# Warm-up products spread over the last arrivals of the image, in a two-layer image kernel on eight cores

## The chip, the cores and the metric

The kernel runs on the 8 cores of one Trainium2 chip. Each core takes one image of a batch of eight and runs the same program; no data goes between the cores. The metric is the device time in microseconds of the slowest core. Cores 0 to 3 are on one die, cores 4 to 7 on the other.

## The reference, cut to what matters

Each image `x` has 256 channels and 128 x 128 pixels. Both layers begin with a group norm over 32 groups of 8 channels, so no product of the first layer can be finished before the mean and the variance of the whole image are known.

```
g = v.reshape(B_, G, C_ // G, H_, W_)                       # _gn: G = 32
m = mean(g, axis=(2, 3, 4)); s = var(g, axis=(2, 3, 4))
x = x + linear_attention(_gn(x), qkv_w, conv_w, conv_b, gamma, beta)   # 4 heads of 32
x = x + conv1x1(_gn(x), w_conv + squeeze_excite(pooled))
```

The first layer projects the normed image to queries, keys and values, takes a softmax of the queries over the head's channels and of the keys over all pixels, forms the 32 x 32 context of each head, applies it to the queries, projects back to 256 channels and norms the result. The second layer is a 1 x 1 convolution whose weights are corrected by a small network on the pooled image.

## The kernel before, in words

**Tiling.** The 16384 pixels are 32 chunks of T = 512 (NCH = 32), and the 256 channels are two halves of 128 partitions (NH = 2). The whole image stays in SBUF as `x_sb`. Projections and most other large products are f32, cut into a high and a low part.

**Stages.** First the image arrives and its statistics are taken. Then comes pass one over the chunks: projection to queries and keys (L724 for chunk 0, L740 for the others), running maximum of the keys (transposes L748 and L752), the sum over pixels (L768). After it come small products (L824 and on), the mixing back to 256 channels (L854), and the second layer (L952), whose chunks are stored as they are done.

**The load of the image.** SyncE issues the loads in order: twelve pairs of chunks (0 to 23), then the single chunks 24 to 28 (17 entries of `pieces`, each with its semaphore `x_in[n]`, L282 to L284), then the chunks 29 to 31 (`LATE`) by halves, with the semaphores `x_late[c, h]` (L285 to L287). So `x_in[-4]`, `x_in[-3]`, `x_in[-2]` and `x_in[-1]` stand for chunks 25, 26, 27 and 28. All of them are issued ahead of time and arrive in that order; SyncE itself waits for the two halves of chunk 31 (L313) before it loads the tokens of pass one.

**The statistics.** VectorE waits for each piece and takes the statistics of 512 elements at a time (L992). The second halves of chunks 22 to 27 are summed by ScalarE instead (L518, L520), two chunks at a time, and folded in by GpSimd (L398 to L403). After chunk 25 VectorE aggregates the chunks 0 to 21 (L998), scales the mean and the second moment (L1000, L1001), and signals `xmost_ready`. Then it goes on with chunks 26 to 28 (L992) and the late half chunks (L1005), aggregates the rest (L1009) and signals `xstat_ready`.

**TensorE in this stretch.** A product with the matrix `group` averages over the 8 channels of a group. It is made in two parts that accumulate: L699 with the mean of most chunks, behind `xmost_ready`, and L705 with the mean of the rest, behind `xstat_ready`. VectorE then forms the deviation (L1012), the negative mean (L1014) and the variance (L1019), L709 averages the variance, ScalarE takes the root (L530, L532) and scales the weights (L536), VectorE makes their low parts (L1028), and the first projection (L724) starts. An engine's queue is worked in the order in which the program lists it.

**Warm-up products.** `warm(n)` (L693 to L696) issues n products of the identity with itself, 128 columns each, into a bank of PSUM that nobody reads at that time. They carry no data. An f32 product appears in the trace as two records. In the stretch before L705 there are two runs, nine products behind chunk 28 and three behind the first half of chunk 31; four more stand behind L705 and three behind L709.

Of the kernel before, what the change touches and what calls it, by code (L numbers as in the profile page):

```python
# [26 lines left out]
def block_program(nc, x, x_tok, qkv_t, conv_t, vecs_in, w1_t, se1_t, se_w, out):  # L27
# [23 lines left out]
    NCH = x.shape[0]  # L51
    NH = x.shape[2]
# [8 lines left out]
    LATE = range(NCH - 3, NCH)  # L61
# [5 lines left out]
    with ctx:  # L67
# [3 lines left out]
        def sem(name):  # L71
            return ctx.enter_context(nc.semaphore(name))
# [131 lines left out]
        x_in = [sem(f"x_in{n}") for n in range(len(pieces))]  # L204
        x_late = {(c, h): sem(f"x_late{c}_{h}") for c in LATE for h in range(NH)}
# [480 lines left out]
        def _(pe):  # L686
# [6 lines left out]
            def warm(n, dst=PS[:, 0, :]):  # L693

                for _ in range(n):
                    mm(dst[:, 0:P], ident[:, :], ident[:, :], start=True, stop=True)  # L696

            pe.wait_ge(xmost_ready, 1)
            mm(ps_gmean, group[:, :], CC, start=True, stop=False)  # L699
            pe.wait_ge(x_in[-1], 16)  # L700
            warm(9)
            pe.wait_ge(x_late[NCH - 1, 0], 16)
            warm(3)
            pe.wait_ge(xstat_ready, 1)
            mm(ps_gmean, group[:, :], mv[:, 1, :, 0], start=False, stop=True).then_inc(xmean_ps, 1)  # L705
            warm(4)
# [531 lines left out]
```

## Time and profile before

| | us |
|---|---|
| Median of 3 runs | 418.13 (416.65 to 419.01) |
| Profiled execution, its own time | 419.02 |
| Span of its slowest core (core 0) | 417.3 |
| Span of its fastest core (core 7) | 406.4 |
| TensorE busy on core 0 | 359.7 (86%) |
| VectorE busy | 308.1 (74%) |
| ScalarE busy | 244.9 (59%) |
| GpSimd busy | 207.5 (50%) |

The span goes from the first to the last instruction of a core; the profiled execution's own time is 1.7 us longer. The names of engines in the rows are PE (TensorE's products), PEld (its weight loads), DVE (VectorE), ACT (ScalarE), POOL (GpSimd) and SP (SyncE). A busy share is an average over stages: in the first 50 us TensorE does nearly nothing, and after that it is busy almost without a break.

### The profile page before, as it was taken

The page shows a single profiled execution, that of the slowest core. Times are in us where ns is not written, and L with a number is a line of the kernel's source. Part 1 is how long each engine was busy: PE and PEld are TensorE (multiplying, and loading weights), DVE is VectorE, ACT ScalarE, POOL GpSimd, SP SyncE. Part 2 cuts the span into 40 slices and gives each one's busy share as a digit, 9 for nine tenths or more (in the row PEclk, how much of TensorE's full clock was granted, in tenths as well). Part 3 has the DMA queues.
Part 4 walks back from the last instruction along what each step waited for, and adds up shares of the span by engine and source line. Part 5 has one row for each costly group of instructions (what it writes and reads, how often), then busy time and mean ns, then how long its engine had stood idle before and what let it go on. Part 6 is the DMA issues. An engine that isn't in the chain of part 4 may idle for free.

```text
span 417.3 us, 6154 instructions; the slowest of 8 cores (406.4 to 417.3 us)
## 1 busy us (share of the span) xinstructions
PE 359.7 (86%) x2123; PEld 318.5 (76%) x2123; DVE 308.1 (74%) x547; ACT 244.9 (59%) x464; POOL 207.5 (50%) x186
## 2 busy tenths in 40 slices
PE   0000089999999999999999998999999999999997
PEld 0000078999999999999999987888887888888886
DVE  3777677888888888888888875776763767666665
ACT  1000616877787777877788755888773434344441
POOL 2000013866655566566655647998933434343441
PEclk9999978999999999999999999888889889898989
DMA  7999965333444334443444359787700534353435
GB/s 204 324 337 337 325 219 144 126 107 125 150 152 138 107 136 151 149 122 115 149 151 150 110 156 295 223 277 154 202 0 2 200 154 201 151 203 151 201 152 201
DMA packets 36942, 72.50 MB, mean 174 GB/s; under 512 B 2608, under 2 KB 19376, under 8 KB 36656
## 3 DMA queue, kind: packets, MB, share of 16 engines
q1 hardware_dynamic: 36912, 72.12, 52.5%
q8 instruction: 17, 0.28, 0.3%
q14 instruction: 13, 0.11, 0.1%
HBM read 47.47 MB, written 25.69 MB: 175 GB/s over the span
## 4 chain that ended last, share of the span: by engine, by line
PE 84%; SPq 9%; DMA 4%; DVE 2%; issue 0%; ACT 0%; DVEq 0%
PE PS L952 23%; PE PS L740 20%; PE PS L768 14%; PE PS L854 12%; SPq L283 7%; DMA x_sb<-x 4%; PE PS L776 3%; PE PS L759 3%; PE PS L696 2%; PE PS L748 2%; SPq L287 1%; PE PS L724 1%; PE PS L752 1%; PE PS L929 1%; DVE bn L1005 1%
## 5 line engine op out<-in xcount | busy, mean ns | idle before, releaser
L740 PE MATMUL PS<-wqk,xhl 128*128 128x256 f32 x744 | 100.5, 290 | 0.0
L740 PEld LDWEIGHTS PS<-wqk,xhl 128*128 128x128 f32 x744 | 93.6, 189 | 1.6
L952 PE MATMUL PS<-xhl,ws 128*128 128x512 f32 (+1 forms) x378 | 93.1, 413 | 0.0
L952 PEld LDWEIGHTS PS<-xhl,ws 128*128 128x128 f32 x378 | 77.2, 206 | 15.7
L493 POOL TENSOR_TENSOR xhl<-x_sb,xhl 128x512 fp32r<-128x512 f32 x32 | 41.5, 1299 | 61.8 <-ACT xhl L674 54.0
L674 ACT ACTIVATE xhl<-x_sb 128x512 fp32r<-128x512 f32 x62 | 39.0, 632 | 53.5 <-PE PS L952 53.5
L1195 DVE SCALAR_TENSOR_TENSOR x_sb<-PS,sm,x_sb 128x512 f32<-128x512 f32 (+1 forms) x65 | 47.5, 743 | 27.7 <-PE PS L952 26.9
L768 PE MATMUL PS<-xt,work 128*128 128x258 f32 x256 | 64.9, 383 | 0.3 <-ACT work L546 0.3
L411 POOL TENSOR_TENSOR work<-work,bn 128x512 f32<-128x512 f32 x32 | 33.6, 1050 | 60.0 <-DVE bn L1074 60.0
L525 ACT ACTIVATE xhl<-x_sb,sm 128x512 fp32r<-128x512 f32 x63 | 44.8, 715 | 16.0 <-PE PS L740 7.2
L768 PEld LDWEIGHTS PS<-xt,work 128*128 128x128 f32 x256 | 43.6, 189 | 6.8 <-ACT work L546 0.7
L1151 DVE SCALAR_TENSOR_TENSOR x_sb<-PS,sm,x_sb 128x2048 f32<-128x2048 f32 (+2 forms) x21 | 38.2, 1841 | 10.9 <-PE PS L854 10.6
L422 POOL TENSOR_TENSOR xhl<-work,xhl 128x512 fp32r<-128x512 f32 x30 | 38.2, 1274 | 15.5 <-ACT xhl L525 15.3
L699 PE MATMUL PS<-sm,group 128*128 128x2 f32 x2 | 0.6, 348 | 49.6 <-DVE sm L1001 49.6
L992 DVE BATCH_NORM_STATS2 bn<-x_sb 128x6 f32<-128x512 f32 x52 | 32.5, 682 | 12.9 <-DMA x_sb<-x 12.9
L416 POOL TENSOR_TENSOR qhl<-work,qhl 128x512 fp32r<-128x512 f32 x31 | 39.7, 1281 | 1.5 <-ACT qhl L563 1.5
L699 PEld LDWEIGHTS PS<-sm,group 128*128 128x128 f32 x2 | 0.5, 310 | 49.5 <-issue 49.5
L1057 DVE TENSOR_TENSOR work<-PS,gram 128x512 f32<-128x512 f32 x32 | 22.1, 692 | 15.3 <-ACT gram L577 15.1
L1034 DVE TENSOR_REDUCE ctxm<-PS 128x128 f32<-128x512 f32 x32 | 22.0, 687 | 13.6 <-PE PS L740 11.7
L518 ACT ACTIVATE work<-x_sb 128x1024 bf16<-128x1024 f32 x3 | 3.2, 1057 | 39.7 <-DMA x_sb<-x 39.7
L546 ACT ACTIVATE work<-work 128x512 f32<-128x512 f32 x32 | 20.3, 634 | 8.0 <-DVE work L1057 8.0
L971 DVE SCALAR_TENSOR_TENSOR xhl<-x_sb,sm,xhl 128x512 fp32r<-128x512 f32 x33 | 24.6, 751 | 0.1
(218 smaller groups left out, 624.5 us busy)
## 6 DMA issues: line engine op xcount, KB each, us to landing
xt<-x_tok SPq DMA_DIRECT2D x32, 512.0 KB, 4.1
x<-x_sb SPq DMA_DIRECT2D x31, 512.0 KB, 2.6
x_sb<-x SPq DMA_DIRECT2D x12, 1024.0 KB, 21.6
q_dram<-work SPq DMA_DIRECT2D x30, 256.0 KB, 2.9
work<-q_dram SPq DMA_DIRECT2D x8, 512.0 KB, 6.5
xt<-q_dram SPq DMA_DIRECT2D x6, 512.0 KB, 6.2
x_sb<-x SPq DMA_DIRECT2D x5, 512.0 KB, 19.9
work<-se_w SPq DMA_DIRECT2D x4, 512.0 KB, 5.4
```

The lines of the kernel that those rows point to most:

```text
L411: gp.tensor_tensor(q4, q4, qinv[:, u, :].rearrange("p (t e) -> p t e", e=HEADS)[:, :, :, None] .to_broadcast([P, NT, HEADS, DH]), ALU.mult ...
L416: gp.tensor_tensor(qhl_tok[:, g % 2, :, 1, :], q_tok[:, g % 2, :, :], qhl_tok[:, g % 2, :, 0, :].bitcast(F32), ALU.subtract).then_inc(ql_r ...
L422: gp.tensor_tensor(xhl[:, g % 2, 1, 1, :], x_mid[:, g % 2, :], xhl[:, g % 2, 0, 1, :].bitcast(F32), ALU.subtract).then_inc(xl_ready, 1)
L493: gp.tensor_tensor(xhl[:, b, 1, h, :], x_sb[:, n, h, :], xhl[:, b, 0, h, :].bitcast(F32), ALU.subtract).then_inc(x1l_pool, 1)
L525: sc.activation(xhl[:, g % 2, 0, h, :], x_sb[:, g, h, :], ACT.Identity, bias=NM[:, h:h + 1]).then_inc(xh_ready, 1)
L674: sc.activation(xhl[:, n % 2, 0, h, :], x_sb[:, n, h, :], ACT.Copy).then_inc(x1h_ready, 1)
L740: last = mm(ps_qk[g % 2][:, t, :], xhl[:, g % 2, b, h, t * P:(t + 1) * P], wqk[:, a, h, :], start=(n == 0), stop=(n == len(PARTS) * NH - 1))
L768: last = mm(ps_S[g], e_tok[:, g % 2, t, :], xt_v[:, g % 2, t, :], start=(t == 0), stop=(t == NT - 1))
L854: last = mm(mixed_banks(2 * n + c, 1, h)[:, 0, :], MThl[:, a, h * P:(h + 1) * P], q_pairs[n][:, c, b, :], start=(m == 0), stop=(m == len(P ...
L952: last = mm(final(n, o, cols), WS[:, a, h, o * P:(o + 1) * P], parts[:, b, h, cols], start=(h == halves[0] and m == 0), stop=(h == halves[ ...
L1151: v_.scalar_tensor_tensor(x_sb[:, c:c + size, h, :], mixed_banks(c, size, h), A[:, h:h + 1], x_sb[:, c:c + size, h, :], ALU.mult, ALU.add) ...
L1195: v_.scalar_tensor_tensor(x_sb[:, n, o, cols], final(n, o, cols), DD[:, o:o + 1], x_sb[:, n, o, cols], ALU.add, ALU.add).then_inc(ring_use ...
```

## The change

The two old runs ahead of L705 are replaced by ten short ones and a last run without a wait. The first three new runs have five products each, behind chunks 25, 26 and 27; then three behind chunk 28, three behind each of the six half chunks of 29 to 31, and four more with no wait of their own. What is behind L705 stays.

```diff
             pe.wait_ge(xmost_ready, 1)
             mm(ps_gmean, group[:, :], CC, start=True, stop=False)
+            for n in (-4, -3, -2):
+                pe.wait_ge(x_in[n], 16)
+                warm(5)
             pe.wait_ge(x_in[-1], 16)
-            warm(9)
-            pe.wait_ge(x_late[NCH - 1, 0], 16)
             warm(3)
+            for c in LATE:
+                for h in range(NH):
+                    pe.wait_ge(x_late[c, h], 16)
+                    warm(3)
+            warm(4)
             pe.wait_ge(xstat_ready, 1)
             mm(ps_gmean, group[:, :], mv[:, 1, :, 0], start=False, stop=True).then_inc(xmean_ps, 1)
             warm(4)
```

## Rows read from the trace of the kernel before

**Rows 1.** The cores: span and mean granted clock, cores 0 and 3.
```profile
core 0: 417.3 us, clock 0.943
...
core 3: 414.7 us, clock 0.951
```

**Rows 2.** The page's chain that ended last, core 0, by engine.
```profile
PE 84%; SPq 9%; DMA 4%; DVE 2%; issue 0%; ACT 0%; DVEq 0%
```

**Rows 3.** The chain by time, core 0: start us, us, what.
```profile
37.68 17.04 DMA x_sb<-x
...
54.74 2.59 DVE bn L1005 x4
...
57.40 0.72 DVE mv L1009 x2
```

**Rows 4.** TensorE's timeline, core 0: start us, us, line, form, records, idle before, releaser.
```profile
49.57 0.56 PE L699 MATMUL PS<-sm,group 128*128 128x2 f32 x2 [49.57 <-DVE sm L1001]
51.72 3.60 PE L696 MATMUL PS<-ident 128*128 128x128 f32 x18 [1.59 <-DMA x_sb<-x]
56.01 0.94 PE L696 MATMUL PS<-ident 128*128 128x128 f32 x6 [0.69 <-DMA x_sb<-x]
58.16 0.59 PE L705 MATMUL PS<-mv,group 128*128 128x2 f32 x2 [1.22 <-DVE mv L1009]
58.61 2.05 PE L696 MATMUL PS<-ident 128*128 128x128 f32 x8
...
68.41 1.68 PE L740 MATMUL PS<-wqk,xhl 128*128 128x256 f32 x12
```

**Rows 5.** Windows: stretch, busy by engine, granted clock, DMA; core 0 twice, then core 3.
```profile
51.50:55.50 4.00, 3.60 (x18) 3.42 (x18) 3.23 (x6) 0.82 (x2) 1.03 (x5) 1.00 0.96 316
58.00:59.00 1.00, 0.83 (x4) 0.84 (x5) 0.32 (x3) 0.00 (x0) 0.00 (x0) 0.50 0.16 31
58.00:59.00 1.00, 1.00 (x11) 0.92 (x9) 0.79 (x4) 0.72 (x1) 0.00 (x0) 1.00 1.07 374
```

**Rows 6.** TensorE's timeline, core 2.
```profile
51.06 4.21 PE L696 MATMUL PS<-ident 128*128 128x128 f32 x18 [1.43 <-DMA x_sb<-x]
55.96 1.65 PE L696 MATMUL PS<-ident 128*128 128x128 f32 x6 [0.69 <-DMA x_sb<-x]
```

**Rows 7.** TensorE's timeline, core 3.
```profile
48.42 0.56 PE L699 MATMUL PS<-sm,group 128*128 128x2 f32 x2 [48.42 <-DVE sm L1001]
50.56 4.21 PE L696 MATMUL PS<-ident 128*128 128x128 f32 x18 [1.58 <-DMA x_sb<-x]
55.17 1.31 PE L696 MATMUL PS<-ident 128*128 128x128 f32 x6 [0.40 <-DMA x_sb<-x]
57.34 0.38 PE L705 MATMUL PS<-mv,group 128*128 128x2 f32 x2 [0.86 <-DVE mv L1009]
57.59 1.14 PE L696 MATMUL PS<-ident 128*128 128x128 f32 x8
...
59.08 0.91 PE L696 MATMUL PS<-ident 128*128 128x128 f32 x6
...
64.27 0.33 PE L748 MATMUL PS<-ident,ctxm 128*128 128x128 f32 x1
64.36 0.96 PE L740 MATMUL PS<-wqk,xhl 128*128 128x256 f32 x6
...
65.29 1.68 PE L740 MATMUL PS<-wqk,xhl 128*128 128x256 f32 x12
```

**Rows 8.** TensorE's timeline at the end of pass one, core 0, then core 3.
```profile
252.58 0.41 PE L824 MATMUL PS<-ident,spare 128*128 128x128 f32 x2 [0.67 <-DVE spare L1080]
249.50 0.41 PE L824 MATMUL PS<-ident,spare 128*128 128x128 f32 x2 [0.67 <-DVE spare L1080]
```

**Rows 9.** Timelines of VectorE and, last row, of ScalarE, core 0.
```profile
46.57 0.69 DVE L992 BATCH_NORM_STATS2 bn<-x_sb 128x6 f32<-128x512 f32 x1 [0.64 <-DMA x_sb<-x]
...
51.70 1.29 DVE L992 BATCH_NORM_STATS2 bn<-x_sb 128x6 f32<-128x512 f32 x2 [1.02 <-DMA x_sb<-x]
52.90 1.27 DVE L1005 BATCH_NORM_STATS2 bn<-x_sb 128x6 f32<-128x512 f32 x2
50.04 1.06 ACT L518 ACTIVATE work<-x_sb 128x1024 bf16<-128x1024 f32 x1 [1.13 <-DMA x_sb<-x]
```

**Rows 10.** Windows, core 0.
```profile
120.00:160.00 40.00, 40.00 (x291) 37.50 (x290) 32.99 (x69) 32.34 (x70) 23.96 (x21) 1.00 0.42 139
360.00:400.00 40.00, 40.00 (x161) 33.13 (x160) 27.91 (x41) 16.76 (x27) 17.73 (x14) 0.87 0.43 173
```

## The prediction

> **What bounds the kernel now.** I read the spans of the cores first: core 0 sets the time with 417.3 us, core 3 of the same die ends at 414.7 [rows 1]. The chain of work that ended last is TensorE for 84% [rows 2]: from the first projection on, what comes late on TensorE ends late. The change lies ahead of that, where the image has just arrived, so the question is which wait ends last there. The chain by time says it [rows 3]: DMA until 54.72, then the last four statistics on VectorE (L1005), then their aggregation (L1009, which starts at 57.40), and only then TensorE. The order of TensorE's own work is in its timeline [rows 4]: the first group-mean product (L699) at 49.57, nine warm-up products (18 records, since each f32 product is recorded as two) from 51.72, three from 56.01, then the second group-mean product (L705) at 58.16, the moment the aggregation is there. In front of L705 TensorE is idle (1.22 us behind VectorE): the warm-ups of before are wholly hidden. L705 is the critical instruction: it sits behind every warm-up in an in-order queue.
>
> The clock is the other thing to see. Core 0 was granted 0.50, the 1.2 GHz level, in 58 to 59 us, while core 3 had 1.00, the 2.4 GHz level, in the same stretch [rows 5]. The row of 51.5 to 55.5 us also says 1.00, but the pace contradicts it: 18 warm-up records took 4.21 us on core 2 [rows 6]. Two paces follow. Slow: 4.21 us for 18 records less 2.05 us for 8 [rows 4, 6] is 2.16 us for 10, 0.216 us a record. Fast: on core 3 eight records took 1.14 us and six 0.91 [rows 7], 0.115 a record. A product of two records is thus 0.43 us slow and 0.23 us fast.
>
> When did the clock rise in the kernel before? On core 0 the 18 records took 3.60 us, 0.61 less than all slow; at 0.10 saved a record, six were fast, so it rose about 2.8 us into the run, near 54.5 us. It was lost again by 58, after the gaps. Core 3's eighteen took the full 4.21 and its next six took 1.31 [rows 7], between core 2's 1.65 and core 0's 0.94: it rose about 5.4 us after its first product, and kept the level. So the clock is won 2.8 to 5.4 us after the first product, and before L705 it can be lost again.
>
> **What being fast is worth.** From L705 to the twelve projections behind L752 core 0 needs 68.41 - 58.16 = 10.25 us, core 3 65.29 - 57.34 = 7.95 [rows 4, 7]: 2.30 us. It isn't lost later: at L824, the end of the first pass, core 0 stands at 252.58 (194.42 behind its L705) and core 3 at 249.50 (192.16 behind) [rows 8], 2.26 us.
>
> **The change part by part.** It removes two runs (9 and 3 products) and puts in 5+5+5 behind chunks 25, 26 and 27, 3 behind chunk 28, 3 behind each of six half chunks, and 4 more: 15 + 3 + 18 + 4 = 40 products in front of L705, where 12 stood. Nothing else moves; no DMA is issued by TensorE, and SP, which waits for the same arrivals, isn't touched.
>
> The new waits are meant to space the products out, but what stands before them in the queue is L699, which waits for VectorE's sums of the first chunks and starts at 49.57. By then chunk 25 is in: its statistic is the one at 46.57, ahead of these sums [rows 9]. Chunks 26 and 27 are in at 50.04 at the latest, where ScalarE starts on the pair [rows 9]. So 15 products start as one block right behind L699. The gap from L705 to the products behind it is 0.45 us [rows 4], so the block starts at 49.57 + 0.45 = 50.02. Fifteen slow products last 6.4 us, to 56.4. In that time chunk 28 (statistic at 51.70) and the half chunks of the statistics that start at 52.90 are there. The first half of the last chunk is in by 56.01, where it released the three old products [rows 4], and the second by 56.7, since four L1005 run without a pause from 54.74 to 57.33 [rows 3, 9]; in the new order their products are due only at 59.0 and 59.7. So from the 16th product on no wait holds: the 40 are one uninterrupted run, and L705 stands behind it.
>
> Its length: I let the clock rise at the same moment as before on core 0, 54.5, which is 4.5 us of continuous products: 4.5 / 0.43 = 10.5 products slow, 29.5 left at 0.23 = 6.8 us, end 61.3. L705 moves from 58.16 to 61.3, +3.1 us. The bounds: rise after 2.8 us gives 6.5 slow and 33.5 fast, end 50.02 + 2.8 + 7.7 = 60.5, +2.4; rise after 5.4 us gives 12.6 slow and 27.4 fast, end 61.7, +3.6. A satisfied wait between two runs may cost nothing or as much as the longer first step of a run does; this trace shows no such wait. Below, zero. The nearest row is the change over from the transposition L748, at 64.27, to the projections behind it, at 64.36 [rows 7]: 0.09 us, so at most 0.1 for each of nine waits, 0.9 us in sum. I take zero, since the queue is full and these semaphores were set long before. Nor is the value below zero: a wait doesn't shorten a product.
>
> Against it stands the gain: with an unbroken run up to L705, core 0 goes through the following chain at the fast pace and gets back 2.30 us. The net on core 0 is 3.1 - 2.3 = +0.8 us, with ends 2.4 - 2.3 = +0.1 and 3.6 + 0.9 - 2.3 = +2.2. The span of 417.3 becomes 418.1, and the profiled execution's 419.02 becomes 419.8. The median of the runs shown is 418.13, 0.9 below that execution; added to it the change gives **418.9 us**. Core 3, already fast, loses without a gain: its L699 begins at 48.42 [rows 7], the same 4.5 + 6.8 us behind 48.87 end at 60.2, +2.8 on 57.34, so 414.7 becomes 417.5, under core 0's 418.1. The slowest core stays one that was slow in this stretch.
>
> The cover: 12 old products cost nothing because VectorE's aggregation ends at 58.1 in any case. In the new kernel that cover is used up at 58.1, and 61.3 - 58.16 is what sticks out.
>
> **The rivals.**
> (a) The fast clock isn't kept or isn't in force on the core that ends last: the delay is paid and the gain isn't. Place: L705 to L752 on the slowest core; price: +3.1 without the 2.3, so 421.2, slower. For it: core 0 had reached the fast pace at 54.5 and lost it by 58. Against: it lost it over 2.3 us of gaps between the runs, and core 3, with 1.14 us of products between short waits, kept it. It decides as soon as more than 1 us of the 2.3 is missing.
> (b) The products never reach the fast pace ahead of L705, as core 2 hardly did: 40 x 0.43 = 17.2 us, end 67.2, +9.1, so 427.2. Against: core 2 had gaps too.
> (c) The rise comes almost with the first product (L699 and an early phase help): 40 x 0.23 = 9.2 us, end 59.2, +1.1, less 2.3 = -1.2, so 416.9. For it: nothing but the spread of the rise over the cores.
> (d) The clock is capped by load. With TensorE busy for all 40 us from 120 to 160 core 0 was granted 1.00, and from 360 to 400, also wholly busy, 0.87 [rows 10]: a lower level under dense work exists on this die. If the dense warm-ups and the chain behind them fell under it, the fast products would take 6.8 / 0.87 = 7.8 us, 1.0 more, and the 7.95 us chain 9.1, 1.2 more: +0.8 + 2.2 = +3.0, so 421.1. Against: 120 to 160, which like the warm-ups is all f32 products, shows no fall. The Trainium skill speaks for such a cap ("TensorE: Matmul & The Clock Gate", Part 1: The HAM clock gate): once three cores of a die run dense matmuls, a peak-current limit is said to hold the whole die at 13/16 of the full clock. By 13/16 in place of the 0.87 that the row has, the same working would give an estimate of 422.3.
> (e) The runs don't block: were the waits really spacing the work (arrivals later than L699 by more than the products take), the last 3 + 4 products would begin at 56, take 7 x 0.23 = 1.6, and L705 would stay at 58.16, with the gain whole: 418.13 - 2.3 = 415.8, faster. Against: the arrival rows [rows 9]; it needs the backlog of 15 slow products, 6.4 us, not to exist.
>
> **How the numbers follow.** The forecast of +0.8 (its own range 418.2 to 420.3) has 0.58; (a) 0.18; (b) 0.02; (c) 0.09; (d) 0.04; (e) 0.09. A measurement of this kernel tells about 0.5% (2.1 us) from nothing. The forecast itself ends up over +2.1 with a chance of some 0.08, given the spread of the single runs (416.65 to 419.01), and (a) and (d) end within 2.1 us in some 0.04. So slower 0.08 + 0.18 + 0.04 + 0.02 - 0.04 = 0.28, faster 0.09 and a little of (c), 0.10, same 0.62. The range runs from 416.6, below (c), to 421.4, above (a); (b), (e) and the upper edge of (a) are left out.
>
> **What will show it.** In the timeline of TensorE: one run of 80 records in front of L705 with no idle time after the 15th product, starting at 50.0; L705 idle 0 instead of 1.22; its start at 61.3 (60.5 to 62.6). In the windows: granted clock 1.00 right through the projections on all cores, twelve projections 7.95 us after L705, L824 192.2 us after L705. VectorE's wait at L1012 grows from 0.7 to some 4 us. Wrong would be: idle gaps between the short runs (e), a granted 0.50 behind L705 (a), a granted clock between 0.8 and 0.9 there (d), or records at 0.216 us to the end of the run (b).

## The result, and the profile after

The changed kernel takes 419.10 us, the median of 21 runs (417.79 to 420.33); beside it the kernel before took 417.38 us (21 runs). The ratio is 1.0037, with a 95% interval of 1.0026 to 1.0049: slower by 1.5 us, or 0.4%. The forecast was 418.9, or +0.8. Medians are over all executions and ratios over those in which no die was held back by its granted clock; the experiments ran on three further chips, on two of which one and the same kernel ends now near 425 us and now near 443, so kernels are compared only on the same chip and at the same level.

TensorE's timeline of core 0 in the changed kernel (start us, us, engine and line, form, number of records, idle before it) answers to [rows 4]. The lines behind the change are six higher now: L711 is what L705 was, L746 what L740 was, L830 what L824 was.

```profile
49.48 0.56 PE L699 MATMUL PS<-sm,group 128*128 128x2 f32 x2 [49.48 <-DVE sm L1007]
49.91 11.86 PE L696 MATMUL PS<-ident 128*128 128x128 f32 x80
61.60 0.28 PE L711 MATMUL PS<-mv,group 128*128 128x2 f32 x2
61.74 1.14 PE L696 MATMUL PS<-ident 128*128 128x128 f32 x8
...
69.44 1.68 PE L746 MATMUL PS<-wqk,xhl 128*128 128x256 f32 x12
```

Ten runs with ten waits have become one row of 80 records without a gap, and L711 has no idle time of its own. That it starts late is seen on VectorE of the same core: first its last aggregation, then, among its waits (what waited for what, total, times, longest), the one for L711, which was 0.7 us before.

```profile
57.82 0.71 DVE L1015 BATCH_NORM_AGGREGATE mv<-bn 128x2 f32<-128x60 f32 x2
```

```profile
DVE sm L1018 <- PE PS L711: 3.4, 1, 3.4
```

The aggregation ended at 58.53 and the product that needs it started at 61.60, 3.07 us later. On core 7, which ended last, the chain by time runs through the warm-up products themselves:

```profile
51.83 0.56 PE PS L699 x2
52.39 11.52 PE PS L696 x80
63.91 0.12 PE PS L711 x2
```

In the chain of before VectorE's statistics and aggregation held this place [rows 3]. The clock did what the products are there for. These are the windows of core 0 (stretch, busy by engine, granted clock, share of the DMA engines, GB/s), to be read beside [rows 5]:

```profile
50.00:54.00 4.00, 4.00 (x20) 4.00 (x20) 2.96 (x5) 1.47 (x4) 1.03 (x5) 1.00 0.97 270
58.00:62.00 4.00, 4.00 (x38) 4.00 (x37) 0.60 (x3) 0.00 (x0) 0.00 (x0) 1.00 0.87 274
62.00:70.00 8.00, 7.57 (x60) 7.01 (x60) 6.36 (x16) 5.55 (x11) 4.28 (x7) 1.00 0.81 179
```

The first row again says 1.00 while the pace is slow: 20 records in 4 us, against 38 in the second. From L711 to the twelve projections core 0 needs 69.44 - 61.60 = 7.84 us, where it needed 10.25 [rows 4].

Taken over all eight cores of the profiled executions, this is the account up to the first projections. "Late" is the start of the second group-mean product behind the end of the aggregation, "chain" the time from there to the projections behind the second transposition.

| us, mean of 8 cores | late | chain | sum |
|---|---|---|---|
| before | 0.05 | 9.54 | 9.59 |
| changed | 3.10 | 7.84 | 10.94 |
| difference | +3.05 | -1.70 | +1.35 |

Timed, the difference is +1.5 us. The rest of pass one doesn't take part: on core 0 L830 stands at 253.63, 192.03 us behind L711, where [rows 8] give 192.16 on the core that had kept the fast level. The moment at which the image is there isn't changed either: the aggregation ends at 59.00 on the mean of the cores here and at 57.78 in the execution of before, but at 57.49 in the changed kernel's second profile (r_after), so these 1.2 us are spread between executions.

The account can't be read off the spans. Core 0 of the changed kernel ended at 412.0 us, 5.3 earlier than before, although its L830 came 1.05 later: in 330 to 370 us it was granted 0.93, and 0.87 in the profile of the kernel before. The later stages move a span by more than the change does.

### The profile page after: what moved, and what is told of

Its sections match the earlier page's. It is cut to its first block, busy times and chain, and to the rows that moved or that the text cites. A ratio compares the mean times of both kernels' runs of the same rounds, so it can differ in the third digit from the quotient of the medians.

```text
span 417.1 us, 6266 instructions; the slowest of 8 cores (410.9 to 417.1 us)
## 1 busy us (share of the span) xinstructions
PE 360.1 (86%) x2179; PEld 319.7 (77%) x2179; DVE 307.1 (74%) x547; ACT 245.0 (59%) x464; POOL 208.6 (50%) x186
## 4 chain that ended last, share of the span: by engine, by line
PE 85%; SPq 6%; DMA 5%; DVE 1%; ACT 1%; issue 1%; DVEq 0%
PE PS L958 22%; PE PS L746 20%; PE PS L774 14%; PE PS L860 12%; SPq L283 6%; DMA x_sb<-x 5%; PE PS L696 4%; PE PS L782 3%; PE PS L765 3%; PE PS L754 2%; PE PS L758 1%; PE PS L935 1%; PE PS L730 1%; DVE work L1063 0%; DVE ctxm L1040 0%
## 5 line engine op out<-in xcount | busy, mean ns | idle before, releaser
L746 PE MATMUL PS<-wqk,xhl 128*128 128x256 f32 x744 | 100.5, 290 | 0.0
L746 PEld LDWEIGHTS PS<-wqk,xhl 128*128 128x128 f32 x744 | 93.6, 188 | 1.6
L958 PE MATMUL PS<-xhl,ws 128*128 128x512 f32 (+1 forms) x378 | 89.8, 402 | 0.0
L958 PEld LDWEIGHTS PS<-xhl,ws 128*128 128x128 f32 x378 | 74.5, 199 | 15.1
L699 PE MATMUL PS<-sm,group 128*128 128x2 f32 x2 | 0.6, 348 | 51.8 <-DVE sm L1007 51.8
L699 PEld LDWEIGHTS PS<-sm,group 128*128 128x128 f32 x2 | 0.5, 310 | 51.8 <-issue 51.8
```

The source lines that it names most:

```text
L746: last = mm(ps_qk[g % 2][:, t, :], xhl[:, g % 2, b, h, t * P:(t + 1) * P], wqk[:, a, h, :], start=(n == 0), stop=(n == len(PARTS) * NH - 1))
L958: last = mm(final(n, o, cols), WS[:, a, h, o * P:(o + 1) * P], parts[:, b, h, cols], start=(h == halves[0] and m == 0), stop=(h == halves[ ...
```

## The experiments

Ratios are against the kernel before on the same chip. Where no ratio with an interval is given, too few comparable executions stood side by side, and only medians are set next to each other: such a figure below 1 us is not proved. The edits of e_tail and e_none are against the kernel before, the others against the changed kernel.

**The waits taken away (e_block).** All 40 products as one run.

```diff
-            for n in (-4, -3, -2):
-                pe.wait_ge(x_in[n], 16)
-                warm(5)
-            pe.wait_ge(x_in[-1], 16)
-            warm(3)
-            for c in LATE:
-                for h in range(NH):
-                    pe.wait_ge(x_late[c, h], 16)
-                    warm(3)
-            warm(4)
+            warm(40)
```

> The 40 products ahead of the second group-mean product stay, but as one run of 40 with none of the ten new waits. Theory (queue and clock: the waits are already satisfied, the length of the run sets the delay): the same as the changed kernel, ratio to the kernel before 1.003 to 1.005, run of 80 records 11.9 us long or so. Rival 1 (each satisfied wait costs up to 0.1 us): 0.9 us shorter, ratio about 1.002. Rival 2 (the waits space the products): the run would end earlier and leave an idle stretch before the second group-mean product.

Measured: 427.49 us, ratio 1.0050 (1.0017 to 1.0083). TensorE's timeline, core 0:

```profile
49.76 11.69 PE L696 MATMUL PS<-ident 128*128 128x128 f32 x80
61.29 0.28 PE L702 MATMUL PS<-mv,group 128*128 128x2 f32 x2
```

The same row as with ten waits. Mean lateness is 2.88 us against 3.10, and the cores spread from 2.05 to 3.58. The waits themselves cost nothing that the trace shows: in the changed kernel each record behind the rise of the clock starts 0.110 to 0.113 us after the one before it, on all eight cores, also where a wait stands between them. They neither space the products nor cost time: the length of the run sets the delay.

**Twelve products fewer (e_trim, and again as r_trim).** One product instead of three behind each half chunk, 28 in all.

```diff
                     pe.wait_ge(x_late[c, h], 16)
-                    warm(3)
+                    warm(1)
```

> 28 products in place of 40: one behind each half chunk instead of three. Theory: the run ends at about 58 with the aggregation, so the delay of 3.1 us is gone and the 2.3 us of the faster clock stay on the cores that were at the lower level: 417.4 - 2.0 = 415.4 us, ratio 0.994 to 0.997. Rival 1 (clock is not kept without the long run, granted 0.50 behind the second group-mean product): ratio 1.000. Rival 2 (delay does not count because something else ends late): as the changed kernel, 1.004.

Measured: 424.48 us, 3.0 below e_block (427.49) on the same chip, and no execution of the one reaches into those of the other. The six executions of before near that level lie at 424.69 to 426.18, median 425.1.

> 28 products in place of 40, as in the run e_trim. Theory: 0.6 to 0.8% below the changed kernel of this call, since 12 fast products of 0.2 us (2.4 us) and up to 0.7 us more of backlog go, and 0.2 to 0.5% below the kernel before. Rival (the lower time of e_trim came from the chip, not the edit): equal to the changed kernel.

Measured: 413.91 us, against 416.03 for the changed kernel on the same chip (-2.1 us, 0.5%, a little less than expected) and 414.31 for the kernel before. Mean lateness is 0.38 us (e_trim) and 0.43 us (r_trim), chain 7.88 and 7.87. The theory holds for the delay. Against the kernel before, both gains (0.6 and 0.4 us, within the spread of the executions) are smaller than expected: I had again put the clock at 2.3 us, where the sums of lateness and chain over the cores (8.26 and 8.31 against 9.59) allow 1.3. So nearly all of the delay can go and the fast clock stay. TensorE's timeline of e_trim, core 4, shows the waits at work for once: the first 23 products were through before the last half chunk landed.

```profile
49.69 7.19 PE L696 MATMUL PS<-ident 128*128 128x128 f32 x46
57.04 1.38 PE L696 MATMUL PS<-ident 128*128 128x128 f32 x10 [0.17 <-DMA x_sb<-x]
58.55 0.38 PE L711 MATMUL PS<-mv,group 128*128 128x2 f32 x2
```

**The same 40 products, started where their chunks arrive (e_early).** The runs behind chunks 25 to 28 go ahead of the wait for `xmost_ready`.

```diff
+            for n in (-4, -3, -2): pe.wait_ge(x_in[n], 16); warm(5)
+            pe.wait_ge(x_in[-1], 16); warm(3)
             pe.wait_ge(xmost_ready, 1)
             mm(ps_gmean, group[:, :], CC, start=True, stop=False)
-            (the same four runs)
```

> All 40 products stay with their waits, but the runs behind chunks 25 to 28 come ahead of the first group-mean product, not behind it. Theory: they start at 46.5 instead of 50.0 us, the backlog is gone, the waits do space the runs, and the second group-mean product starts with the aggregation near 58.2: 417.4 - 2.3 = 415.1, ratio 0.994 to 0.997. Rival (the spaced runs have gaps in which the clock falls, or it never rises): granted 0.50 behind the second group-mean product on most cores, ratio 1.000 or above.

Measured: 424.48 us, equal to e_trim, again 3.0 below e_block, and 0.6 below the 425.1 of before, less than the 0.3% that was expected at the least, for the same reason. TensorE's timeline, core 0:

```profile
45.71 6.03 PE L696 MATMUL PS<-ident 128*128 128x128 f32 x36 [45.71 <-DMA x_sb<-x]
51.57 0.28 PE L704 MATMUL PS<-sm,group 128*128 128x2 f32 x2
51.71 1.60 PE L696 MATMUL PS<-ident 128*128 128x128 f32 x12
54.31 3.84 PE L696 MATMUL PS<-ident 128*128 128x128 f32 x32 [1.00 <-DMA x_sb<-x]
57.99 0.28 PE L711 MATMUL PS<-mv,group 128*128 128x2 f32 x2
```

With all 40 products, lateness is 0.55 us on the mean, the chain 7.85. It was the late start, behind L699, that made the 40 run over. But the waits still space little: the 18 products ahead of L704 are one run of 36 records on every core, since each next chunk was there before the products of the last were done, and behind L704 only cores 0, 3 and 5 show a gap. The expected spacing, then, isn't what took the delay away; the start 4.2 us earlier is (45.71 on core 0 against 49.91). The first group-mean product now runs at 51.57 instead of some 49.5, which delays nothing, as only L711 adds to it.

**Without the last four (e_best, and again as r_best).** As e_early, without the final `warm(4)`: 36 products.

```diff
                     warm(3)
-            warm(4)
```

> As e_early (runs behind chunks 25 to 28 ahead of the first group-mean product), without the four products that have no wait of their own: 36 ahead of the second group-mean product. Theory: the lateness that e_early still shows (0.3 to 1.2 us behind the aggregation) goes too; ratio to the kernel before 0.993 to 0.997, at or just below r_trim. Rival (the clock falls without them): granted 0.50 behind the second group-mean product on some cores, ratio 0.998 to 1.000.

Measured: 413.39 us, ratio 0.9981 (0.9955 to 1.0007), so not shown to be faster; lateness 0.06 and chain 7.95 us on every core. TensorE's timeline, core 0:

```profile
54.66 2.94 PE L696 MATMUL PS<-ident 128*128 128x128 f32 x24 [0.31 <-DMA x_sb<-x]
58.07 0.38 PE L710 MATMUL PS<-mv,group 128*128 128x2 f32 x2 [0.47 <-DVE mv L1014]
58.31 1.14 PE L696 MATMUL PS<-ident 128*128 128x128 f32 x8
```

The idle time of 0.47 us ahead of L710 is back, VectorE is last again, and the pace behind it is the fast one.

> As e_best (36 products, those behind chunks 25 to 28 ahead of the first group-mean product). Theory: from the aggregation's end to the projections behind the second transposition 8.0 us on every core, against 9.6 on the mean and 10.4 on the worst core before: 1.6 to 2.4 us below the kernel before, ratio 0.994 to 0.997. Rival (0.9981 of the last call is all there is): 0.998 to 1.000.

Measured: 442.87 us, 0.9 us or about 0.2% below the 443.8 of before (the median of its eight executions near that time). In the trace the sum is 8.00 us on the mean again, at most 8.02. The stretch is shortened as predicted, by 1.6 us against the mean of before; of that the timed executions on both chips show about 0.9 us, not the 0.4% expected, and the rival's figure describes them as well. Where the rest stays is open.

**The changed kernel again (r_after).**

> The changed kernel once more, beside the variants of the same call. Theory: ratio to the kernel before 1.002 to 1.006; the second group-mean product starts some 3 us after the aggregation's end on every core.

Measured: 416.03 us, ratio 1.0055 (1.0031 to 1.0079). Mean lateness 3.19 us, chain 7.84, sum 11.03: the same account on another chip.

**Only the gap ahead of the second group-mean product filled (e_tail, and again as r_tail).** The kernel before, its second run lengthened by five.

```diff
             pe.wait_ge(x_late[NCH - 1, 0], 16)
-            warm(3)
+            warm(8)
```

> The kernel before with its second run lengthened from 3 to 8 products, nothing else. Theory (the clock falls because of the idle time right ahead of the second group-mean product, which 5 more products fill): the fast level holds on the cores that had it before the gap, no delay, ratio 0.995 to 0.998. Rival (the early start of the products is what matters, since the engine must be fast first): the level is still slow on several cores and the 8 products, at 0.43 us each, end 0.5 to 1 us late there: ratio 1.000 to 1.003.

Measured: 412.89 us over all executions, ratio 0.9953 (0.9925 to 0.9982), the only variant whose interval lies wholly below 1. TensorE's timeline, core 0:

```profile
49.53 3.66 PE L696 MATMUL PS<-ident 128*128 128x128 f32 x18 [1.36 <-DMA x_sb<-x]
54.47 2.05 PE L696 MATMUL PS<-ident 128*128 128x128 f32 x16 [1.28 <-DMA x_sb<-x]
56.64 0.38 PE L705 MATMUL PS<-mv,group 128*128 128x2 f32 x2
56.88 1.14 PE L696 MATMUL PS<-ident 128*128 128x128 f32 x8
```

The gap between the runs, 1.28 us, is longer than it was in [rows 4], and the fast level holds all the same, on all eight cores (chain 7.84 to 7.95 us). Filling the time ahead of L705 was enough in this execution, as expected; the lateness on cores 4 and 5 (0.27 and 0.31 us, their run began slow) is the rival's, but small.

> As e_tail (the kernel before with 8 products instead of 3 in its second run). Theory: as r_best, 8.0 us on every core, ratio 0.994 to 0.997, and equal to r_best within 0.15%. Rival (on some executions the level is still lost, since the gap between its runs stays): slower than r_best by 0.2% or more.

Measured: 442.61 us, beside 442.87 for r_best, equal within 0.1%. But the trace bears the rival out on two cores. Core 2 of r_tail, and below it core 5 with the window of 57 to 58 us:

```profile
50.55 4.21 PE L696 MATMUL PS<-ident 128*128 128x128 f32 x18 [0.96 <-DMA x_sb<-x]
55.33 3.78 PE L696 MATMUL PS<-ident 128*128 128x128 f32 x16 [0.58 <-DMA x_sb<-x]
58.91 0.43 PE L705 MATMUL PS<-mv,group 128*128 128x2 f32 x2
```

```profile
49.79 3.63 PE L696 MATMUL PS<-ident 128*128 128x128 f32 x18 [1.08 <-DMA x_sb<-x]
55.87 3.62 PE L696 MATMUL PS<-ident 128*128 128x128 f32 x16 [2.45 <-DMA x_sb<-x]
57.00:58.00 1.00, 1.00 (x6) 1.00 (x6) 0.90 (x3) 0.00 (x0) 0.00 (x0) 0.50 0.01 4
```

On core 2 the clock hadn't risen yet: all 16 records went at the slow pace (3.78 us instead of 2.05), and L705 is 1.46 us late. Core 5 had reached the fast pace in its first run (3.63 us for 18 records), lost it over the gap of 2.45 us, and its L705 is 1.30 us late. With the early runs of e_best and r_best none of 16 cores was late. Which of the two is better in time isn't settled.

**No product ahead of the second group-mean product (e_none, and again as r_none).**

```diff
-            pe.wait_ge(x_in[-1], 16)
-            warm(9)
-            pe.wait_ge(x_late[NCH - 1, 0], 16)
-            warm(3)
```

> No warm-up product ahead of the second group-mean product; those behind it stay. Theory (in the kernel before, the fast level that they won was lost again before it was of use on six of eight cores): the second group-mean product starts with the aggregation as before, the chain behind it runs slow on all cores, ratio 1.000 to 1.003. Rival (the 12 products of before were worth the whole 2.3 us on the core that ends last): ratio 1.005 or above.

Measured: 426.27 us, against the 425.1 of before at that level, 0.3% more, the upper edge of the theory. Mean chain 9.85 us.

> As e_none (no product ahead of the second group-mean product). Theory: the chain behind it takes 9.9 us on the mean in place of 9.5, so 0 to 0.6 us above the kernel before, ratio 0.999 to 1.002; the runs of before are worth little on the core that ends last. Rival (they are worth the 2.3 us): 1.004 or more.

Measured: 443.92 us, against 443.8 at that level. Mean chain 9.91 us. So the twelve products of before bought 0.3 to 0.4 us of chain on the mean, of the 2.0 that lie between no product (9.85) and an unbroken run (7.84).

**Forty more products (e_double).**

```diff
-            warm(4)
+            warm(44)
             pe.wait_ge(xstat_ready, 1)
```

> The changed kernel with its last run lengthened from 4 to 44 products, 80 in all ahead of the second group-mean product. Theory (every product beyond the aggregation lies on the path, one for one): 40 more at the fast pace measured after the change, 0.20 us each, 8.0 us above the changed kernel, so ratio to the kernel before about 1.023 (1.021 to 1.026). Rival 1 (the dense run pulls the granted clock down): more than 8.5 us, granted clock under 1.00 in 50 to 70 us. Rival 2 (later stages absorb lateness): less than 7 us.

Measured: 435.28 us; the executions of before at the level that fits are 424.78, 425.08 and 426.35, so +10.2 us or 1.024, and less what the changed kernel costs (1.5 us, by r_after's ratio 2.3) 7.9 to 8.7 for the 40 products. Mean lateness is 12.08 us, 9.0 above the changed kernel's 3.10 and 8.9 above r_after's 3.19. The expected 8.0 was low because I had read 0.20 us a product off a window of 2 us; 9.0 for 40 products is 0.22 us. That is above the 8.5 us that rival 1 named, but its cause isn't there: in the windows of core 2 the run has 1.00, and 0.81 stands only much later. The 7.9 or more in the time speak against rival 2, which wanted less than 7:

```profile
60.00:70.00 10.00, 10.00 (x92) 10.00 (x91) 0.35 (x3) 0.19 (x1) 0.00 (x0) 1.00 0.79 186
...
360.00:400.00 40.00, 40.00 (x154) 33.33 (x153) 26.98 (x39) 16.06 (x26) 16.40 (x13) 0.81 0.40 161
```

Past the aggregation every product is on the path, one for one.

## Why the prediction was right or wrong, point by point

**The number: near, in part by luck.** 418.9 was forecast and 419.10 measured. The base of the forecast, 418.13, the median of three, lies 0.75 us above the 417.38 of 21 executions, and the change put on it, +0.8, was 0.7 below the 1.5 measured. The two errors cancel.

**The backlog: right.** Fifteen products started as a block behind L699, no later wait held, and the 40 were one run. L711 started at 61.60 on core 0 (forecast 61.3), 3.07 us behind the aggregation (forecast +3.1), 3.10 on the mean. e_block shows that the waits didn't matter, e_early that the place in the queue did, e_double that length counts fully. VectorE's wait for it grew to 3.4 us, not to some 4.

**Its composition: two small errors that cancel.** With 0.216 us a slow record and 0.112 a fast one (9.0 us for e_double's 80 additional records), the 11.86 us of core 0 are 26 slow records and 54 fast (5.6 + 6.05, and 0.2 by which the last record is longer, as in [rows 7], where eight fast ones take 1.14): the clock rose 5.6 us after the start, not 4.5, but a fast product takes 0.22 us, not 0.23. On core 6 the run took 12.05 us, by the same working a rise after 6.0 us: beyond my upper bound of 5.4. On core 1, with 10.52 us, it is 2.8, the lower one.

**The satisfied waits at zero: right.** The distance between the records is the same with a wait between them as without; of the 0.9 us that I kept as a bound nothing is seen.

**The gain of 2.3 us: this term was mis-sized.** On core 0 alone it is 10.25 - 7.84 = 2.41 us. But the core that ends last isn't always one that lost the whole of it. Over the eight cores the chain of before had 9.54 us (core 2 only 9.55, cores 3 and 7 7.95 and 7.94), and the gain is 1.70. With that, the sum is +3.05 - 1.70 = +1.35 instead of +0.8, and +1.5 was measured. I had taken one core's execution for the maximum over eight. A mean over the cores isn't the maximum either; that it comes within 0.2 us of the timed difference is agreement, not proof.

**The slowest core stays one that was slow in this stretch: wrong.** In 15 of the 21 executions of the changed kernel a core of 4 to 7 ended last, in the profiled one core 7, which had kept the fast level in the kernel before. Which core ends last is decided by later stages as well: core 7 of before, at the fast level in this stretch like core 3, ended at 406.4, 8.3 us ahead of it.

**The clock holds behind the run: right** on all eight cores, 7.83 or 7.84 us each; rival (a) didn't come, nor (b). My case against (a) had misread the rows: core 0 lost the level over gaps of 0.69 and 1.22 us [rows 4], 1.9 in sum and not 2.3, and the 1.14 us of products named for core 3 are those behind its L705; between its waits stood 1.31 us [rows 7].

**Rival (c), a rise with the first product:** on no core; the earliest is 2.8 us.

**Rival (d), a cap under load:** not in this stretch (1.00 in 62 to 70 us on core 0). But my argument against it was weak: I took from [rows 10] that f32 products don't bring it about. In r_best core 0 was granted 0.83 throughout the first pass, all of it such products:

```profile
80.00:240.00 160.00, 160.00 (x1028) 150.22 (x1027) 117.01 (x244) 113.39 (x244) 86.23 (x74) 0.83 0.38 123
```

The Trainium skill's page "TensorE: Matmul & The Clock Gate" (Part 1: The HAM clock gate) puts the level of its peak-current limit at 13/16, or 0.81. The rows of 0.83 here and 0.81 in e_double agree with that level. The Trainium skill's page says in the same section that it comes within about 5 to 20 us of a third core of the die starting dense matmuls, and for the whole die. These traces don't agree: in the kernel before all eight cores were wholly busy from 120 to 160 us and granted 1.00, and in e_block cores 4 and 5 had a mean of 1.00 and cores 6 and 7, of the same die, 0.93. What sets it off isn't shown by these runs.

**Rival (e), runs that really space the work:** false for the change as made, for the reason given. e_early and e_best come near its outcome, the lateness gone and the clock won, but by starting early; their first 18 products aren't spaced either.

## What to carry to other kernels

A wait spaces work out only if it is the one that holds. Look at what stands ahead of it in the same queue: here a product that itself waits until after the first three arrivals turned ten short runs into one long one. And a wait holds only if the work behind the one before it is done sooner: even without that product ahead of them, the first four runs of e_early were one. Filler work in an in-order queue is free up to the moment at which the real operand is there and costs its whole length beyond, so place it by the end time of what it must not delay, start it early, and leave out what would run over. Where the time is the maximum over cores, size a gain from all of them.

## What the runs showed of the hardware

The granted clock of a stretch can read 1.00 while the products run at half pace: core 2 of before had 18 records in 4.21 us and six in 1.65 [rows 6] under windows that say 1.00 from 48 to 66 us. The distance between records is what tells.

The rise to the fast level came between 2.8 and 6.0 us after the first product of an unbroken run in the changed kernel, on cores that run the same program. In the kernel before, core 0 lost the level around gaps of 0.69 and 1.22 us, core 3 kept it around 0.40 and 0.86, and e_tail's core 0 kept it around one gap of 1.28. Cores 5 and 7 of the kernel before had nearly the same work (18 records in 4.21 us, six in 0.94) and the same gap ahead of L705, and core 5 lost the level (eight records behind it in 2.06 us) where core 7 kept it (1.14 us):

```profile
55.59 0.94 PE L696 MATMUL PS<-ident 128*128 128x128 f32 x6 [0.99 <-DMA x_sb<-x]
57.75 0.45 PE L705 MATMUL PS<-mv,group 128*128 128x2 f32 x2 [1.22 <-DVE mv L1009]
58.07 2.06 PE L696 MATMUL PS<-ident 128*128 128x128 f32 x8
```

```profile
55.46 0.94 PE L696 MATMUL PS<-ident 128*128 128x128 f32 x6 [0.65 <-DMA x_sb<-x]
57.62 0.38 PE L705 MATMUL PS<-mv,group 128*128 128x2 f32 x2 [1.23 <-DVE mv L1009]
57.86 1.14 PE L696 MATMUL PS<-ident 128*128 128x128 f32 x8
```

The length of a single gap doesn't decide; what does was not tried apart.

An f32 product of 128 columns takes 0.43 us at the slow level and 0.22 at the fast one, half as long.
